# A decoder layer on one core: transposes of a bfloat16 copy by DMA, a new placing of scalings, copies and comparisons, and a new order of the work

## The diff under test

- `round_x1` (now always on ScalarE) is followed by a DMA transpose from SBUF to SBUF on SyncE's queue; the four TensorE transposes of a batch and the copy out of PSUM are gone. The queue's program is new: each transpose waits for its rounding, and loads and stores stand between the transposes.
- The transposed attention output lands in PSUM in the order of heads (`pv(n)[:, g::GH, :]`), so that `invert_sums` and `divide` read it in that order.
- The residuals and results are addressed as heads x 16; the table `IN_PSUM` is zero throughout, so the residuals stay in SBUF as before.
- `project` takes its two halves in the other order, and two more warm-up products stand ahead of the first `approximate`.
- All five programs have a new order; in TensorE's, groups of `approximate`, `score` and `weigh` stand next to one another in more places. The bank tables are new.
- The engines per batch are chosen anew. Calls before and after:

| operation | before | after |
|---|---|---|
| `normalise_x1` | DVE 16 | DVE 5, ACT 11 |
| `shift_of(n, 0)` | none | DVE 11 |
| `result` | DVE 12, ACT 4 | DVE 6, ACT 10 |
| `shift_of(n, 2)` | DVE 4 | DVE 10 |
| `round_x1` | ACT 12, DVE 4 | ACT 16 |
| `transpose_x1_b` | PE 16 | DMA 16 |
| `copy_x1T_b` | ACT 15, DVE 1 | none |
| `copy_yT` | ACT 16 | ACT 13, DVE 3 |
| `copy_x1T` | ACT 16 | ACT 15, DVE 1 |
| `ternary_above` | DVE 11, POOL 5 | DVE 10, POOL 6 |

```diff
-PROJ = (3, 5, 1, 7, 3, 6, 5, 2, 3, 4, 0, 7, 2, 2, 1, 5)
+PROJ = (5, 0, 7, 1, 4, 3, 5, 4, 0, 6, 4, 1, 1, 2, 1, 4)
...
+HALVES = (1, 0)
...
         def pv(n):
-            return p_out(n).rearrange("p s (g w) -> p s g w", g=GROUPS)
+            return p[OUT[n]][:].rearrange("p (h w) -> p h w", h=HEADS)
+
+        def residual(n, i):
+            if IN_PSUM[i][n]:
+                return pv(n)[:, :, 0:HD] if i == 1 else heads(p[(ATT, None, FFN)[i][n]][:, 0:DIM])
+            return heads((r1, r2, r3)[i][n % 2][:])
...
+            def transpose_x1_b(n):
+                sp.dma_start_transpose(x1T_b[n % 2][:], x1_b[n % 2][:].rearrange("p h s -> p (h s)")).then_inc(x1T_b_in[n % 2], 16)
...
+            load_vals(1)
+            sp.wait_ge(x1_b_done, 1)
+            transpose_x1_b(0)
+            load_vals(2)
             load_x(7)
...
-                for g in range(2):
+                for g in HALVES:
                     if n == 0:
                         pe.wait_ge(w_in_ready[g], 1)
                     last = nc.tensor.matmul(p[PROJ[n]][:], xT_s[n % XR][:, g, :], w_in[:, g, :],
...
-            def transpose_x1_b(n):
-
-                for g in range(GROUPS):
-                    last = nc.tensor.transpose(tile16(X1BT[n], GROUPS, TOK)[:, g, :],
-                                               x1_b[n % 2][:, GH * g:GH * (g + 1), :].rearrange("p h s -> p (h s)"),
-                                               ident_b[:])
-                last.then_inc(x1T_b_done, 1)
...
-                    last = nc.tensor.transpose(p_out(n)[:, g, :], outT_s[n % 2][:, g, :], ident_s[:])
+                    last = nc.tensor.transpose(pv(n)[:, g::GH, :], outT_s[n % 2][:, g, :], ident_s[:])
...
+            def normalise_x1(n):
+
+                nc.scalar.activation(x1[n % X1R][:, :, 0:HD], residual(n, 0), ACT.Identity,
+                                     bias=shift[0][n % 2][:], scale=rstd[0][n % 2][:]).then_inc(x1_done_act, 1)
...
-            def copy_x1T_b(n):
-
-                nc.scalar.activation(x1T_b[n % 2][:], tile16(X1BT[n], GROUPS, TOK), ACT.Copy).then_inc(x1T_b_copied, 1)
...
-                nc.vector.reciprocal(rden[n % 2][:].rearrange("p (s g) -> p s g", s=GH), pv(n)[:, :, :, HD]).then_inc(rden_done, 1)
+                nc.vector.reciprocal(rden[n % 2][:], pv(n)[:, :, HD]).then_inc(rden_done, 1)
...
-                nc.vector.tensor_tensor(att[n % 2][:].rearrange("p (g s d) -> p s g d", g=GROUPS, s=GH),
-                                        pv(n)[:, :, :, 0:HD],
-                                        rden[n % 2][:].rearrange("p (s g) -> p s g", s=GH).unsqueeze(3)
-                                        .to_broadcast([128, GH, GROUPS, HD]), ALU.mult).then_inc(att_done, 1)
+                nc.vector.tensor_tensor(attention(n), pv(n)[:, :, 0:HD],
+                                        rden[n % 2][:].unsqueeze(2).to_broadcast([128, HEADS, HD]), ALU.mult).then_inc(att_done, 1)
```

More of the change, by code:

```diff
@@ L238, in _ @@
             load_x(8)
+            sp.wait_ge(x1_b_done, 2)
+            transpose_x1_b(1)
+            load_vals(3)
+            load_xT(13)
+            sp.wait_ge(x1_b_done, 3)
+            transpose_x1_b(2)
+            load_keys(2)
+            load_xT(14)
+            load_vals(4)
+            load_keys(3)
+            sp.wait_ge(x1_b_done, 4)
+            transpose_x1_b(3)
+            load_keys(4)
+            sp.wait_ge(x1_b_done, 5)
+            transpose_x1_b(4)
+            sp.wait_ge(x1_b_done, 6)
@@ L251, in _ @@
[L251 to L254, removed]
+            load_vals(7)
+            sp.wait_ge(approx, 6)
+            transpose_x1_b(7)
+            store(0)
+            load_vals(8)
+            sp.wait_ge(pv_done[3], 4)
+            load_vals(9)
+            sp.wait_ge(pv_done[2], 5)
+            load_vals(10)
+            sp.wait_ge(pv_done[2], 6)
+            load_vals(11)
+            sp.wait_ge(x1_b_done, 9)
+            transpose_x1_b(8)
@@ L421, in _ @@
             root(4, 0)
+            pool.wait_ge(exps[1], 1)
             mask(0, 1)
+            pool.wait_ge(exps[0], 1)
+            mask(0, 0)
+            pool.wait_ge(exps[2], 1)
+            mask(0, 2)
+            mask(0, 3)
+            y_imaginary(7)
+            pool.wait_ge(var[0], 6)
+            variance(5, 0)
+            y_real(8)
+            pool.wait_ge(ve_done[0], 6)
+            root(5, 0)
+            pool.wait_ge(exps[3], 2)
+            mask(1, 3)
+            pool.wait_ge(exps[1], 2)
@@ L435, in _ @@
[L435 to L440, removed]
+            pool.wait_ge(x2_done, 1)
+            ternary_above(0)
+            mask(1, 2)
+            y_imaginary(8)
+            pool.wait_ge(var[2], 1)
+            variance(0, 2)
+            pool.wait_ge(ve_done[2], 1)
+            root(0, 2)
+            pool.wait_ge(exps[3], 3)
+            mask(2, 3)
+            pool.wait_ge(exps[2], 3)
@@ L482, in _ @@
             root(1, 1)
-            mask(4, 2)
-            mask(4, 3)
+            root(6, 0)
+            pool.wait_ge(var[0], 8)
+            variance(7, 0)
+            pool.wait_ge(ve_done[0], 8)
+            root(7, 0)
+            pool.wait_ge(exps[3], 4)
+            mask(3, 3)
+            y_imaginary(10)
+            pool.wait_ge(exps[2], 4)
+            mask(3, 2)
+            pool.wait_ge(exps[3], 5)
+            mask(4, 3)
+            mask(3, 0)
+            pool.wait_ge(straight, 12)
@@ new lines, in _ @@
+            y_real(11)
+            mask(3, 1)
+            pool.wait_ge(exps[2], 5)
+            mask(4, 2)
+            mask(4, 0)
+            pool.wait_ge(var[1], 3)
+            variance(2, 1)
+            mask(4, 1)
+            pool.wait_ge(ve_done[1], 3)
+            root(2, 1)
+            variance(8, 0)
+            pool.wait_ge(var[2], 2)
+            variance(1, 2)
+            pool.wait_ge(ve_done[0], 9)
+            root(8, 0)
+            pool.wait_ge(var[0], 10)
+            variance(9, 0)
@@ L547, in _ @@
             variance(3, 2)
+            pool.wait_ge(ve_done[1], 6)
+            root(5, 1)
+            pool.wait_ge(var[0], 12)
+            variance(11, 0)
+            pool.wait_ge(x2_done, 6)
+            ternary_above(5)
+            root(3, 2)
+            pool.wait_ge(ve_done[0], 12)
+            root(11, 0)
+            pool.wait_ge(straight, 14)
+            y_real(13)
+            pool.wait_ge(var[2], 5)
+            variance(4, 2)
+            pool.wait_ge(y_cos, 14)
+            y_imaginary(13)
@@ L555, in _ @@
+            root(6, 1)
+            pool.wait_ge(var[0], 13)
+            variance(12, 0)
+            pool.wait_ge(ve_done[0], 13)
+            root(12, 0)
+            mask(8, 1)
+            mask(8, 3)
+            pool.wait_ge(var[1], 8)
+            variance(7, 1)
+            pool.wait_ge(var[0], 14)
+            variance(13, 0)
+            variance(5, 2)
+            pool.wait_ge(ve_done[2], 6)
+            root(5, 2)
+            root(7, 1)
             pool.wait_ge(straight, 16)
             y_real(15)
-            pool.wait_ge(var[0], 13)
@@ new lines, in _ @@
+            pe.wait_ge(keys_in[3], 16)
+            approximate(3)
+            transpose_y(7)
+            pe.wait_ge(maxed[2], 3)
+            transpose_x1(2)
+            pe.wait_ge(maxed[0], 4)
+            pe.wait_ge(masked[0], 2)
+            pe.wait_ge(vals_in[1], 16)
+            weigh(1, 0)
+            weigh(1, 3)
+            weigh(1, 1)
+            pe.wait_ge(xq_done, 1)
+            pe.wait_ge(yT_copied, 6)
+            transpose_xq(0)
+            pe.wait_ge(masked[2], 2)
+            weigh(1, 2)
@@ L1183, in _ @@
             weigh(7, 1)
+            pe.wait_ge(masked[3], 8)
             weigh(7, 3)
             weigh(7, 2)
-            pe.wait_ge(maxed[2], 11)
-            pe.wait_ge(x1T_copied, 10)
-            score(9)
+            pe.wait_ge(added[0], 12)
+            transpose_y(12)
+            pe.wait_ge(maxed[0], 9)
+            transpose_x1(8)
             pe.wait_ge(outT_copied, 8)
             transpose_out(7)
-            pe.wait_ge(maxed[0], 11)
+            pe.wait_ge(att_done, 7)
+            cumulate(14)
+            pe.wait_ge(x1T_copied, 8)
+            pe.wait_ge(crossed, 14)
+            score(8)
+            pe.wait_ge(straight, 15)
+            attend(12)
+            pe.wait_ge(y_done, 14)
+            pe.wait_ge(exps[2], 9)
+            transpose_y(13)
+            pe.wait_ge(xq_done, 6)
+            transpose_xq(5)
+            pe.wait_ge(exps[0], 9)
+            pe.wait_ge(added[0], 13)
+            pe.wait_ge(x1T_b_in[1], 80)
+            pe.wait_ge(keys_in[3], 32)
+            approximate(9)
+            pe.wait_ge(y_done, 15)
+            transpose_y(14)
+            pe.wait_ge(xqT_copied, 6)
+            feed_forward(5)
+            pe.wait_ge(yT_copied, 12)
+            attend(13)
+            pe.wait_ge(maxed[3], 10)
+            pe.wait_ge(x1T_b_in[0], 96)
+            pe.wait_ge(keys_in[4], 32)
+            approximate(10)
+            pe.wait_ge(added[2], 6)
```

(279 more changed lines are left out.)

2338 lines of the change are left out of this document (987 added, 1351 removed).

## The computation

```python
def spectral(x):                                   # first block
    q, kv = heads(x @ W_q.T), heads(x @ W_kv.T)
    qf, kvf = unit(fft(q)), unit(fft(kv))          # each head's spectrum to length 1
    kvf = cumsum(kvf, axis=tokens)
    return ifft(qf * kvf).real @ W_o.T

x1 = layernorm(x + spectral(x))
x2 = layernorm(x1 + causal_softmax_attention(q=x1, k=ctx, v=ctx))
x3 = layernorm(x2 + ternary(x2) @ (ternary(weight) + variation).T)
```

## Where the time went without the edit

| | |
|---|---|
| time, median of 3 | 160.67 us (160.65 to 160.75) |
| profiled execution, its own time | 160.63 us |
| span of that execution | 158.9 us |
| TensorE busy | 142.3 us, 90% of the span |
| VectorE (DVE) busy | 140.4 us, 88% |
| ScalarE (ACT) busy | 117.5 us, 74% |
| GpSimd (POOL) busy | 99.2 us, 62% |
| DMA queue of SyncE (q1) | 16.27 MB, 32.5% of 16 engines |
| chain that ended last | DVE 42%, PE 30%, POOL 12%, ACT 8% |
| granted TensorE clock, mean | 0.983 of full speed |

### Profiler output for the unedited kernel

One profiled execution on the slowest core, in us unless ns is written; L12 is line 12 of the kernel. 1 busy time (PEld: TensorE's weight loads), 2 busy tenths in 40 slices (PEclk: granted clock), 3 DMA queues, 4 the chain that ended last, 5 costly groups with the idle time before them and its releaser, 6 DMA issues.

```text
span 158.9 us, 4915 instructions
## 1 busy us (share of the span) xinstructions
PE 142.3 (90%) x1821; PEld 96.2 (61%) x1821; DVE 140.4 (88%) x428; ACT 117.5 (74%) x320; POOL 99.2 (62%) x210
## 2 busy tenths in 40 slices
PE   6999999999999999899999999987979899978450
PEld 2844566645777766468655767755747667865230
DVE  0148999999999998999989999999999899999872
ACT  3116566567996899956897898897968988988761
POOL 4000256141489178957777971999766998998742
PEclk9999999999999999999999999999999999999985
DMA  4968702398330123503058232032106011020222
GB/s 105 286 197 238 257 8 66 103 294 304 99 103 2 41 95 103 194 8 127 11 182 270 80 101 67 4 102 77 65 0 199 5 37 37 0 70 0 86 78 71
DMA packets 13624, 16.58 MB, mean 104 GB/s; under 512 B 1568, under 2 KB 9504, under 8 KB 13600
## 3 DMA queue, kind: packets, MB, share of 16 engines
q1 hardware_dynamic: 13600, 16.27, 32.5%
HBM read 14.16 MB, written 2.10 MB: 102 GB/s over the span
## 4 chain that ended last, share of the span: by engine, by line
DVE 42%; PE 30%; POOL 12%; ACT 8%; issue 5%; POOLq 0%; DVEq 0%
DVE x L2067 15%; PE p L747 13%; POOL rstd L349 5%; POOL probs L355 4%; PE p L767 3%; PE p L753 3%; DVE x L2048 3%; POOL ve L344 3%; ACT dev L1449 2%; ACT probs L1431 2%; DVE x L2053 2%; PE p L802 2%; PE p L718 2%; DVE xq L2062 2%; DVE r L2028 2%
## 5 line engine op out<-in xcount | busy, mean ns | idle before, releaser
L355 POOL TENSOR_SCALAR_AFFINE_SELECT probs<-probs 128x512 f32<-128x512 f32 x64 | 41.0, 659 | 4.9 <-ACT probs L1431 4.0
L2067 DVE TENSOR_REDUCE x<-p 128x4 f32<-128x512 f32 x64 | 41.2, 681 | 0.0
L1431 ACT ACTIVATE probs<-p 128x512 f32<-128x512 f32 x64 | 34.9, 603 | 4.8 <-PE p L802 4.8
L747 PE MATMUL p<-w_in,xT_s 128*128 128x512 f32 x64 | 30.2, 602 | 0.3 <-ACT w_in L1391 0.3
L349 POOL TENSOR_TENSOR rstd<-ve,power 128x1 f32<-128x1 f32 x48 | 28.2, 588 | 2.3
L1449 ACT ACTIVATE dev<-r,neg 128x256 f32<-128x256 f32 x48 | 24.3, 510 | 3.8 <-DVE neg L2040 3.2
L344 POOL TENSOR_SCALAR ve<-spread 128x1 f32<-128x1 f32 x48 | 11.1, 231 | 22.2 <-ACT dev L1449 19.4
L334 POOL TENSOR_TENSOR y<-y 128x112 f32<-128x112 f32 x16 | 6.8, 425 | 23.0 <-DVE y L2012 22.9
L802 PE MATMUL p<-x1T,keys 32*128 32x128 f32 x512 | 18.8, 283 | 2.4 <-DVE x L2067 1.7
L802 PEld LDWEIGHTS p<-x1T,keys 32*128 32x128 f32 x512 | 15.8, 186 | 7.4 <-issue 2.7
L809 PE MATMUL p<-probs,vals 128*32 128x128 f32 x512 | 19.8, 278 | 0.5 <-POOL probs L355 0.2
(11 more groups left out here) (75 smaller groups left out, 268.7 us busy)
## 6 DMA issues: line engine op xcount, KB each, us to landing
vals<-ctxV SPq DMA_DIRECT2D x16, 256.0 KB, 3.6
keys<-ctxK SPq DMA_DIRECT2D x16, 256.0 KB, 2.9
xT_s<-xT SPq DMA_DIRECT2D x16, 128.0 KB, 3.1
x_s<-x SPq DMA_DIRECT2D x16, 128.0 KB, 2.7
out<-res SPq DMA_DIRECT2D x16, 128.0 KB, 1.7
wq_s<-w_q SPq DMA_DIRECT2D x1, 256.0 KB, 2.7
wkv_s<-w_kv SPq DMA_DIRECT2D x1, 256.0 KB, 4.0
fw_s<-ffn_wT SPq DMA_DIRECT2D x1, 256.0 KB, 3.9
```

The lines of the kernel that those rows point to most:

```text
L355: nc.gpsimd.affine_select(out=part, in_=part, compare_op=ALU.is_ge, fill=0.0, base=0, pattern=[[0, GH], [1, TOK]], channel_multiplier=-1). ...
L747: last = nc.tensor.matmul(p[PROJ[n]][:], xT_s[n % XR][:, g, :], w_in[:, g, :], start=(g == 0), stop=(g == 1))
L1431: nc.scalar.activation(probs[n % 2][:, c, :, :].rearrange("p g q -> p (g q)"), p[SCORES[n][c]][:], ACT.Exp, scale=HD ** -0.5).then_inc(exp ...
L2067: nc.vector.tensor_reduce(x1[n % X1R][:, c::GH, HD], p[APPROX[n][c]][:].rearrange("p (h k) -> p h k", h=GH), AX.X, ALU.max, negate=True).t ...
```

## Measured

The kernel now needs 1.7% less time.

The changed kernel takes 158.18 us (median of 4, 157.33 to 158.54), beside 160.71 us (160.65 to 160.84) for the kernel before: ratio 0.9834, 95% interval 0.9811 to 0.9856. That is 2.5 us or 1.7% faster, about half of the forecast 4.7 us. The runs now lie 1.2 us apart, those of before 0.2 us. The profiled execution took 157.33 us, with a span of 155.6 us.

What follows compares the result with a forecast made beforehand. VectorE was taken to bound the kernel: 10.2 us leave it, 4.1 us of shifts and about 1 us net of copies come, so 160.7 becomes 155.6; half a microsecond back for the DMA transpose gives 156.0 us, between 151.5 and 165.0.

Steps and rivals of the forecast that it cites:

- all that leaves VectorE: From about 20 to 145 us VectorE hardly pauses; what leaves it should leave the time, if the other engines keep up.
- VectorE's work falls by 5 us: On VectorE: 10.2 us of scalings, results and roundings go; 4.1 us of shifts and about 1 us net of copies come.
- the 6.1 reckoned: On VectorE: scalings (5.6 us), results (3.0) and roundings (1.6) leave, 10.2 us together, against 4.1 us of added shifts.
- ScalarE can hold it in its idle time: ScalarE loses copies of 9.0 and 1.8 us, gains 11.9 us; some 1 us more, which its idle time can hold.
- TensorE's relief doesn't stand against the gain: TensorE loses 6.2 us of transposes and gains about 1 us of warm-up; the sum doesn't stand against VectorE's gain.
- The DMA transpose at half a microsecond: Transpose latency mostly hidden by two buffers, except at the first batch and near the end; half a microsecond given back.
- an estimated 1.5 us for TensorE and copy: Roughly 1.5 us for the replaced TensorE transposes and copy, against 2.7 us for a plain load of the same 128 KB.
- The strongest way to the other side: Transpose takes two or three times the load, rough scores come late, VectorE starves; about 166 us, slower given 0.30.

## Looking back

### Why the prediction was right in direction, and why half the gain came

The prediction said: VectorE hardly pauses between 20 and 145 us, its work falls by 5 us, ScalarE can hold about 1 us more, TensorE is relieved, the new DMA transpose costs half a microsecond; so 156.0 us, faster, between 151.5 and 165.0. Measured: 158.18 us against 160.71, ratio 0.9834 (0.9811 to 0.9856): inside the range, with about half the gain.

**The main cause of the gain: work left VectorE, into room on ScalarE that the removed copies made.** VectorE's busy time fell from 140.4 to 136.0 us, ScalarE's stayed (117.5 to 116.8), since 9.0 us of copies went as the scalings, results and roundings came. Both halves count. With the eleven scalings of the first norm back on VectorE the kernel took 159.79 us, and by the ratios 1.1 of 2.7 us of gain remained. With fifteen copies' worth of work put back on ScalarE alone, behind the copies on which the scores wait, it took 161.84 us, slower than before. Both were tried in the new order of the work; what that order adds by itself wasn't tried.

**Where the other half went.** The forecast gain of 4.7 us is 5.1 us of work less 0.5 us for the transpose, rounded. Of the work 4.4 us left in fact. In the profiled executions the span then fell by 3.3 us, because VectorE idled 1.1 us more; and the median of the runs is 0.8 us above the profiled one. The prediction took the time to fall by all that leaves VectorE. That is the term that was sized too large: 4.4 us of work gave 3.3 us in the profiled executions and 2.5 us by the medians.

**"VectorE's work falls by 5 us": right in kind, 4.4 us in fact.** The moved operations saved 16.9 - 10.4 = 6.5 us, more than the 6.1 reckoned. The three copies of yT and one of x1T took 1.9 us, and the copy and the comparison that left gave back about 1.1 us. The rest is drift of operations that weren't touched, such as a step of the norms that went from 3.2 to 3.9 us, and the ternary step from 7.5 to 7.9 us. That the total came out near is partly luck.

**"ScalarE can hold it in its idle time": the step that was too easy.** Its sum did fit, but the prediction took idle time as free. ScalarE now works 18.9 and 19.1 of 20 us from 100 to 140 us, and a further 9.7 us of dummy copies on it cost 3.7 us: it then had no pause left from 120 to 140 us, and VectorE fell from 19.34 to 18.34 of 20 us there. The other direction: eleven scalings back on VectorE added 1.9 us of busy time there, took 4.7 us off ScalarE and cost 1.6 us.

**"TensorE's relief doesn't stand against the gain": no run contradicts it.** The 6.2 us of transposes, put back on TensorE as dummies, left the kernel no slower (156.79 us), though TensorE was then busy 91% of the span. Why it became faster is open.

**The DMA transpose at half a microsecond: not refuted, but not for the reason given.** It lands 3.1 us after its issue in the median (2.4 to 5.8), in place of an estimated 1.5 us for TensorE and copy. That is hidden except at one batch, and not at the first or near the end, as the prediction had it: for batch 11, at 104 to 110 us, the transpose was issued behind two loads of keys and took 5.6 us, and VectorE stood for 1.16 us. With the rough scores made from a constant tile, so that nothing waited for a transpose, VectorE's work between 100 and 120 us went from 18.60 to 19.73 of 20 us and the kernel took 157.46 us. So a late transpose may explain a part of the missing gain, 0.7 us by the medians, but the intervals reach down to nothing, and the profiled span fell by only 0.1 us.

**The strongest way to the other side was real, in the old order.** The prediction put a late transpose that starves VectorE at 166 us. With the DMA transposes alone, in the order of before, the kernel took 167.67 us: TensorE waited 6.2 us for them in four places, and after the two longest waits its granted clock fell from 1.00 to 0.50 of full speed for some 3 us each. In the changed kernel's order the transposes are hidden but for batch 11. The order alone, without transposes or new engines, wasn't tried, so what it is worth by itself is open.

The Trainium skill, page "DMA: Bandwidth & Descriptors", section "Rules for kernel authors", advises to issue a DMA early and to wait for it late, so that its fixed cost is covered. The runs agree in direction: TensorE waited 6.2 us, in four places, for the same sixteen transposes in the order made for the short way, and 1.22 us, in one place, where the order leaves room.

### What to carry to other kernels

Where two engines are both busy nine tenths of the time in the stretch that matters, a move from one to the other pays only if something leaves the second as well; count what the change takes off both before booking the gain, and book less than the whole length of what leaves. An idle share over the whole span (ScalarE's is a quarter) doesn't make the move free, when the second engine is full in the stretch that counts. A DMA in place of work on the engines is a trade of busy time for latency: here it was hidden where its producer had been moved ahead, and it lost in an order made for the short way. Plan with the slow landings beside other transfers, and not with the median alone. When a dummy put back costs nothing, that engine's share of busy time, however high, isn't what holds the kernel back.

### What the runs showed of the hardware

- A DMA transpose of 128x512 bfloat16 within SBUF held the issuing queue for 1.19 us in the median (2.31 us at the most), nearly three times a plain load's 0.43 us. It landed after 2.4 us at the least, 3.1 us in the median and 5.8 us at the most. The three slowest (5.5 to 5.8 us) were issued within 0.5 us of the end of a load's issue; that the loads are the reason wasn't tested.
- Sixteen of them raised the queue's packets from 13,600 to 22,304, 544 for each, and its share of the DMA engines' time from 32.5% to 45.0%; in the order of before, the same packets came to 39.4%.
- With the DMA transposes in the order of before, TensorE's granted clock was 0.50 of full speed for some 3 us after each of two waits of about 2 us; after the wait of 1.22 us in the changed kernel it stayed at 1.00.
- The changed kernel's runs spread by 1.2 us where those of before spread by 0.2 us, and dummies on TensorE made it faster (156.79 us). What moves it wasn't found; taking the wait for the DMA away didn't narrow the spread.
